# Pair weights of a feature-interaction tower: the upper half of the partitions loaded through a second DMA queue

### What is the reference?

```python
e = jnp.stack([tbl_0[ids[:, 0]], tbl_1[ids[:, 1]], ...], axis=1)      # 1024 x 32 x 64
p, q = e[:, ROW_IDX], e[:, COL_IDX]                                   # the 496 pairs i < j
z = jnp.einsum('bne,hne,bnh->bn', p, kernel, q)                       # kernel 64 x 496 x 64, the pair weights
h = jnp.concatenate([z, dense_ctx], axis=1)                           # 1024 x 512
h = jnp.maximum(h @ W_top1 + b_top1, 0.0)                             # 512 x 512
h = jnp.maximum(h @ W_top2 + b_top2, 0.0)                             # 512 x 256
y = h @ W_top3                                                        # 256 x 1
```

### Which lines change?

Before, SyncE issues both halves of every piece of the pair weights (partitions 0 to 63, then 64 to 127). After, SyncE issues only the lower halves, still behind the same waits on `emb_kept`. ScalarE issues the upper halves, all quads in one go at the start of its program, ahead of its first row sum and with no wait. TensorE waits for a semaphore of each queue in place of one. The rest of the diff rewrites the schedule as explicit lists (units, orders, places of the row sums and of the gathers, sizes of chunks) that are the same as the ones computed before.

```diff
+K_PIECES = [[(first, min(first + K_DMA, 2 * (k + 1) * (k + 1))) for first in range(2 * k * k, 2 * (k + 1) * (k + 1), K_DMA)]
+            for k in range(QUADS)]
...
         k_loaded = [sem(f"k_loaded{k}") for k in range(QUADS)]
+        k_loaded_below = [sem(f"k_loaded_below{k}") for k in range(QUADS)]
...
         @block.sync
...
             def load_k(k):
-                for first in range(2 * k * k, 2 * (k + 1) * (k + 1), K_DMA):
-                    last = min(first + K_DMA, 2 * (k + 1) * (k + 1))
-                    for s in range(2):
-                        sp.dma_start(k_sb[s * EMBED:(s + 1) * EMBED, first:last, :].rearrange("p n h -> p (n h)"),
-                                     k_blocks[:, (s * 2 * NPART + first) * P:(s * 2 * NPART + last) * P])\
-                          .then_inc(k_loaded[k], 16)
+                for first, last in K_PIECES[k]:
+                    sp.dma_start(k_sb[0:EMBED, first:last, :].rearrange("p n h -> p (n h)"),
+                                 k_blocks[:, first * P:last * P]).then_inc(k_loaded[k], 16)
...
-            for k in range(1, 4):
+            for k in range(1, K_FREE):
                 load_k(k)
-            for k in range(4, QUADS):
-                sp.wait_ge(emb_kept, k - 3)
+            for k in range(K_FREE, QUADS):
+                sp.wait_ge(emb_kept, k - K_FREE + 1)
                 load_k(k)
...
         @block.scalar
         def _(act):
+            def load_k(k):
+                for first, last in K_PIECES[k]:
+                    act.dma_start(k_sb[EMBED:P, first:last, :].rearrange("p n h -> p (n h)"),
+                                  k_blocks[:, (2 * NPART + first) * P:(2 * NPART + last) * P])\
+                       .then_inc(k_loaded_below[k], 16)
...
+            for k in range(QUADS):
+                load_k(k)
             for u in range(NUNIT):
...
                 if kind == "inner":
                     if q == 0:
-                        pe.wait_ge(k_loaded[k], 32 * -(-(4 * k + 2) // K_DMA))
+                        pe.wait_ge(k_loaded[k], 16 * len(K_PIECES[k]))
+                        pe.wait_ge(k_loaded_below[k], 16 * len(K_PIECES[k]))
```

More of the change, by code:

```diff
@@ L16 @@
 HIDDEN1, HIDDEN2 = 512, 256
[L17 to L20, removed]
 COUPLES = FIELDS // 2
 QUADS = FIELDS // 4
-NQUAD = CHUNKS * QUADS
 MT1, MT2 = HIDDEN1 // P, HIDDEN2 // P
 BANK = 512
+HALF = BANK // 2
 GROUPS = 4
+CHUNK_TILES = [2, 2, 2, 2]
+CHUNKS = len(CHUNK_TILES)
+TILES = sum(CHUNK_TILES)
+FIRST_TILE = [sum(CHUNK_TILES[:q]) for q in range(CHUNKS)]
+CHUNK_OF = [q for q in range(CHUNKS) for _ in range(CHUNK_TILES[q])]
+ROWS = [P * tiles for tiles in CHUNK_TILES]
+NQUAD = CHUNKS * QUADS
 def part_list():
@@ L41, with field_pairs @@
 NPART = len(PARTS)
-ORDER = ["", "ff", "bbbb", "fbffbf", "bbfbbbfb", "fffbffbfbb", "fbbffffbffbf", "bfffbffbfbffff"]
+OWN = [[n for n in range(NPART) if PARTS[n][0] == k] for k in range(QUADS)]
+BATCH_PAIRS = [0, 0, 2, 1, 3, 2, 2, 2]
+FIRSTS = [[OWN[k][1 + m * k + x] for x in range(0, k - 1, 2) for m in range(2)][:BATCH_PAIRS[k]] for k in range(QUADS)]
+FIRST_PARTS = [n for firsts in FIRSTS for n in firsts]
+def field_pairs(k):
+    parts = [n for n in OWN[k][1:] if n not in FIRST_PARTS and n - 1 not in FIRST_PARTS]
+    pairs, left = [], []
+    for n in parts:
+        if n + 1 in parts and PARTS[n + 1][1] == PARTS[n][1] and PARTS[n][2] % 4 == 0:
+            pairs.append((n, n + 1))
+        elif not any(n in pair for pair in pairs):
+            left.append(n)
+    pairs += [(left[i], left[i + 1]) for i in range(0, len(left), 2)]
+    return sorted(pairs)
@@ L50, in unit_list @@
+FIELD_PAIRS = [field_pairs(k) for k in range(QUADS)]
+SLOTTED = [n for k in range(QUADS) for n in [OWN[k][0]] + [n for pair in FIELD_PAIRS[k] for n in pair]]
+NS = len(SLOTTED)
+ORDERS = ['i0 i1 f1 f1 i2 b2 b2 b2 b2 i3 f3 b3 f3 f3 b3 f3 i4 b4 b4 f4 b4 b4 b4 f4 b4 i5 f5 f5 f5 b5 f5 f5 b5 f5 b5 b5 '
[7 rows of a table added]
 def unit_list():
     units = []
[L52 to L59, removed]
+    for q in range(CHUNKS):
+        halves = CHUNK_TILES[q] == 1
+        waiting = {}
+        for k in range(QUADS):
+            waiting["i", k] = [((OWN[k][0],), 0)]
+            waiting["f", k] = [(pair, 0) for pair in FIELD_PAIRS[k]] if halves \
+                else [((n,), 0) for pair in FIELD_PAIRS[k] for n in pair]
+            waiting["b", k] = [((n, n + 1), t) for n in FIRSTS[k] for t in range(CHUNK_TILES[q])]
+        for word in ORDERS[q].split():
+            parts, t = waiting[word[0], int(word[1])].pop(0)
+            units.append((q, {"i": "inner", "f": "fields", "b": "batch"}[word[0]], int(word[1]), parts, t))
+        assert not any(waiting.values())
@@ L78 @@
-VECTOR_SUMS = [q * NB + max(v for v in range(NB) if BATCHED[v] <= u) for q in range(CHUNKS) for u in SUM_UNITS[q]]
-POOL_SUMS = [q * NB + BATCHED.index(u) for q in range(CHUNKS) for u in POOL_UNITS[q]]
+NUNIT = len(UNITS)
+STARTS = [min(u for u in range(NUNIT) if UNITS[u][0] == q) for q in range(CHUNKS)] + [NUNIT]
+FIRST_OF = {(q, k): u for u, (q, kind, k, _, _) in enumerate(UNITS) if kind == "inner"}
+SUMMED = [u for u in range(NUNIT) if UNITS[u][1] != "batch"]
+BATCHED = [u for u in range(NUNIT) if UNITS[u][1] == "batch"]
@@ L80 @@
+SUM_INDEX = {u: a for a, u in enumerate(SUMMED)}
+BATCH_INDEX = {u: v for v, u in enumerate(BATCHED)}
+VECTOR_SUMS = {0: 5, 11: 27, 18: 46}
+POOL_SUMS = {24: 102, 39: 135, 42: 145, 48: 173, 63: 205, 66: 214, 72: 240, 80: 252, 86: 264, 89: 268, 91: 275, 94: 284}
 assert not set(VECTOR_SUMS) & set(POOL_SUMS)
@@ L83 @@
 BIL_RING, PROD_RING, ROWS_RING, IN_RING = 3, 8, 5, 4
[L85 to L89, removed]
+ZROWS_RING = 1
+GATHER_RING, GATHER_SETS = 4, 3
+SUM_GROUPS = [[4, 2, 4, 2, 2, 2, 2, 2, 2, 2, 2, 2, 2, 2, 4, 2, 2], [4, 2, 4, 2, 2, 2, 2, 2, 2, 2, 2, 2, 2, 2, 4, 2, 2],
+ [4, 2, 4, 2, 2, 2, 2, 2, 2, 2, 2, 2, 2, 2, 4, 2, 2], [4, 2, 4, 2, 2, 2, 2, 2, 2, 2, 2, 2, 2, 2, 4, 2, 2]]
 REDUCE_LAG = 3
+GROUP_LAGS = {}
+HEAD_UNITS = [[9, 14, 25, 57], [9, 14, 25, 57], [9, 14, 25, 57]]
+TRANSPOSE_LEAD = 2
+K_FREE = 4
 SUM_LAG = 2
@@ L123, in scalar_sums_before, with batched_before, gathers_before, slots_of @@
     return v - vector_sums_before(v) - pool_sums_before(v)
[L126 to L147, removed]
+def batched_before(u):
+    return sum(1 for x in BATCHED if x < u)
+def gathers_before(q):
+    return FIELDS * FIRST_TILE[q]
+def slots_of(u):
+    _, kind, _, parts, _ = UNITS[u]
+    if kind == "inner":
+        a = SLOTTED.index(parts[0])
+        return [2 * a, 2 * a + 1]
+    return [2 * SLOTTED.index(n) + s for n in parts for s in range(2)]
+def slot_row(slot):
+    s = slot % 64
+    return slot // 64, 32 * (s % 4) + 2 * (s // 4)
+GROUP_UNITS = []
+GROUP_CHUNK = []
+GROUP_PHASE = []
+for _q in range(CHUNKS):
+    _own = [u for u in SUMMED if UNITS[u][0] == _q]
+    assert sum(SUM_GROUPS[_q]) == len(_own)
+    for _n in SUM_GROUPS[_q]:
+        _group, _own = _own[:_n], _own[_n:]
+        _banks = {slot_row(slot)[0] for u in _group for slot in slots_of(u)}
+        assert len(_banks) == 1, (_q, _n)
+        GROUP_UNITS.append(_group)
+        GROUP_CHUNK.append(_q)
+        GROUP_PHASE.append(_banks.pop())
+NGROUP = len(GROUP_UNITS)
+GROUP_OF = {u: b for b in range(NGROUP) for u in GROUP_UNITS[b]}
+LAST_GROUP = {(GROUP_CHUNK[b], GROUP_PHASE[b]): b for b in range(NGROUP)}
+FIRST_GROUP = {(GROUP_CHUNK[b], GROUP_PHASE[b]): b for b in reversed(range(NGROUP))}
+GROUP_AT = [GROUP_UNITS[b][-1] + GROUP_LAGS.get(b, REDUCE_LAG) for b in range(NGROUP)]
+assert GROUP_AT == sorted(GROUP_AT)
+REDUCED_AT = {u: [b for b in range(NGROUP) if GROUP_AT[b] == u] for u in range(NUNIT)}
+WRITES = {}
+for _u in SUMMED:
+    for _slot in slots_of(_u):
+        _bank, _row = slot_row(_slot)
+        WRITES.setdefault((UNITS[_u][0], _bank, _row // 32), []).append(_slot)
 def block_list():
@@ L194, in z_row @@
             return 2 + half, row
-    u = [v for v in range(NU) if UNITS[v][:2] in (("inner", part), ("fields", part))][0]
-    a = summed_before(u)
-    if UNITS[u][0] == "fields":
+    a = SLOTTED.index(part)
+    if PARTS[part][1] is not None:
         bank, row = slot_row(2 * a + s)
@@ L213, in dense_of @@
 def dense_of(k, side):
-    bank, row = slot_row(2 * summed_before(FIRST_OF[k]) + 1)
+    bank, row = slot_row(2 * SLOTTED.index(OWN[k][0]) + 1)
     return FREE_ROWS.index((2 * bank + 1, row + side))
@@ L225, in transpose_unit @@
     q, k = divmod(n, QUADS)
-    first = q * NU + FIRST_OF[k]
-    return max(first - 2, q * NU + FIRST_OF[k - 1] + 1) if k else max(first - 2, 0)
+    first = FIRST_OF[q, k]
+    return max(first - TRANSPOSE_LEAD, FIRST_OF[q, k - 1] + 1) if k else max(first - TRANSPOSE_LEAD, 0)
 TRANSPOSED_AT = [[n for n in range(NQUAD) if transpose_unit(n) == u] for u in range(NUNIT)]
[L233 to L244, removed]
+PIECES = [["l1", "l2", "l3"] if tiles == 1 else ["l1a", "l1b", "l2", "l3"] for tiles in CHUNK_TILES]
+KEPT_BEFORE = {"l1": 0, "l1a": 0, "l1b": 2, "l2": 4, "l3": 6}
```

(205 more changed lines are left out.)

203 lines of the change are left out of this document (97 added, 106 removed), and 7 rows, old and new, of the table ORDERS.

### Where does the old version spend its time?

The page is one execution under the profiler, slowest core; times in us unless marked ns, Lnnn a source line. Parts: engine busy times, 40 slices in busy tenths (PEclk is TensorE's granted clock), DMA queues, the critical chain, the costliest instruction groups (busy, mean ns, idle before and its releaser), DMA issues.

```text
span 426.9 us, 9631 instructions
## 1 busy us (share of the span) xinstructions
PE 382.8 (90%) x2912; PEld 220.4 (52%) x2912; DVE 331.9 (78%) x360; ACT 324.5 (76%) x2626; POOL 282.3 (66%) x336
## 2 busy tenths in 40 slices
PE   0234899999989999999989999999989999999997
PEld 0113345454554656455655656455655656455656
DVE  1022999999988767999889767999889767999831
ACT  1000499999993999999953999999953999995731
POOL 5777777777774777667777877787777876063200
PEclk9999999999999999999999999999999999999999
DMA  4777893111110111101111111111111010000000
GB/s 119 147 169 158 198 262 83 29 26 30 26 29 12 24 29 27 28 12 24 22 29 29 20 26 30 26 20 25 21 30 27 20 28 15 2 2 1 2 2 0
DMA packets 13637, 19.29 MB, mean 45 GB/s; under 512 B 5584, under 2 KB 6928, under 8 KB 13584
## 3 DMA queue, kind: packets, MB, share of 16 engines
q1 hardware_dynamic: 5392, 10.27, 10.3%
q0 software_dynamic: 8192, 8.40, 9.8%
HBM read 18.65 MB, written 0.00 MB: 44 GB/s over the span
## 4 chain that ended last, share of the span: by engine, by line
PE 73%; ACT 9%; DVE 6%; POOL 5%; issue 4%; DMA 2%; DVEq 0%
PE bil L633 29%; PE bil L618 16%; PE z_ps L653 15%; ACT rows_prod L443 9%; POOL gathered L384 5%; PE side_ps L680 5%; PE side_ps L685 3%; DVE prod L526 2%; PE bil L601 2%; DMA gathered<-in_tbl,ids_sb 1%; PE bil L716 1%; DVE rows_prod L517 1%; PE z_ps L670 1%; PE bil L740 1%; DVE prod L533 1%
## 5 line engine op out<-in xcount | busy, mean ns | idle before, releaser
L443 ACT ACTIVATE rows_prod<-rows_prod 128x64 f32<-128x64 f32 x1296 | 309.6, 244 | 70.7 <-DVE rows_prod L517 70.5
L384 POOL DMA_INDIRECT gathered<-in_tbl,ids_sb x256 | 242.4, 947 | 79.4 <-issue 75.1
L443 ACT ACTIVATION_READ_ACCUMULATOR rows_prod<-rows_prod 128x1 f32 x1296 | 246.8, 190 | 0.0
L526 DVE TENSOR_TENSOR prod<-bil,emb 128x1024 f32<-128x1024 f32 x128 | 153.0, 1217 | 38.1 <-PE bil L633 37.7
L633 PE MATMUL bil<-emb,k_sb 64*128 64x256 f32 x1280 | 167.4, 393 | 6.9 <-DVE emb L505 5.3
L633 PEld LDWEIGHTS bil<-emb,k_sb 64*128 64x128 f32 x1280 | 119.9, 190 | 73.2 <-issue 29.3
L517 DVE TENSOR_TENSOR rows_prod<-bil,gathered 128x1024 f32<-128x1024 f32 x96 | 114.5, 1215 | 2.9 <-PE bil L618 2.6
L618 PE MATMUL bil<-k_sb,emb 64*128 64x512 f32 x384 | 96.4, 602 | 0.0
L653 PE MATMUL z_ps<-prod,sel_sb 128*32 128x512 f32 x576 | 82.5, 602 | 0.0
L402 POOL TENSOR_TENSOR rows_prod<-rows_prod 128x512 f32<-128x512 f32 (+4 forms) x60 | 36.4, 607 | 42.9 <-DVE rows_prod L517 39.0
L618 PEld LDWEIGHTS bil<-k_sb,emb 64*128 64x128 f32 x384 | 34.4, 187 | 23.7 <-DVE prod L526 12.5
(11 more groups left out here) (33 smaller groups left out, 80.4 us busy)
## 6 DMA issues: line engine op xcount, KB each, us to landing
k_sb<-in_k_blocks SPq DMA_DIRECT2D x24, 256.0 KB, 4.9
gathered<-in_tbl,ids_sb POOLq DMA_INDIRECT x256, 2.5
k_sb<-in_k_blocks SPq DMA_DIRECT2D x8, 192.0 KB, 5.8
inner<-in_dense_rows SPq DMA_DIRECT2D x64, 1.0 KB
w_sb<-in_w SPq DMA_DIRECT2D x1, 1024.0 KB
k_sb<-in_k_blocks SPq DMA_DIRECT2D x8, 64.0 KB, 4.6
w_sb<-in_w SPq DMA_DIRECT2D x1, 512.0 KB
ids_sb<-in_ids SPq DMA_DIRECT2D x1, 128.0 KB, 2.1
```

Of the source, the lines that this page charges most:

```text
L384: pool.indirect_dma_start(gathered[:, q % 2, t, field * EMBED:(field + 1) * EMBED], None, tables[field], bass.IndirectOffsetOnAxis(ap=ids_ ...
L443: last = act.activation(row, row, ACT.Copy, accum_out=z_rows[:, t, half, col:col + 1])
L526: dve.tensor_tensor(out, x_y[:, :, :], both.to_broadcast([P, 2, BANK]), ALU.mult)\
```

### How fast was the old version?

| what | before |
|---|---|
| time, median of three runs | 429.21 us (428.93 to 429.5) |
| the profiled execution, span | 426.9 us |
| TensorE busy | 382.8 us (90%) |
| VectorE, ScalarE, GpSimd busy | 331.9, 324.5, 282.3 us |
| TensorE idle for gathered rows, in the whole span | 33.8 us in 5 waits |
| longest of these waits | 18.2 us |
| DMA engines busy, 0 to 10, 10 to 20 and 20 to 30 us | 0.44, 0.77, 0.66 |
| DMA engines busy, 30 to 40, 40 to 50, 50 to 60 and 60 to 70 us | 0.77, 0.89, 0.93, 0.72 |
| DMA engines busy, 70 to 120 us | 0.13 to 0.14 |
| SyncE's DMA issues of pair weights | 40, from 1.2 to 54.3 us |
| granted TensorE clock | full throughout (1.00 in every stretch looked at, to 120 us) |

### Faster or slower?

Run time stayed within half a per cent, up by 0.29%.

The changed kernel takes 430.74 us (median of 18 runs) against 429.06 us before (18 runs): 1.0029 times as long, with a 95% interval of 1.0018 to 1.0041. One of the 18 runs was disturbed (799.6 us) and is left out of the ratio; the others lie between 428.35 and 431.36 us. The change makes the kernel slower, by about 1.2 us by the ratio and 1.7 us by the medians. The profiled executions span 426.9 us before and 429.4 us after.

A forecast was written before the change was run, and what follows sets the result against it. The prediction took gathers to bound the start and TensorE the rest from about 60 us. Quads 2 to 4 coming 1 to 2.5 us earlier gave 429.2 less about 1.7, 427.5 us, range 425.3 to 430.3.

The forecast's parts named there:

- That only the start is affected, and that the gathers set its pace: From about 60 us TensorE is busy nearly throughout; before, it idles 33.8 us for gathers, in five waits.
- That quads 0 and 1 come later and the idle time ahead of quad 2 absorbs it: Start: quads 0 and 1 land a few us later each; TensorE's 7.04 us idle ahead of quad 2 covers it.
- That the gain at quad 2 passes to the end, 1 to 2.5 us: Quads 2 to 4 come 1 to 2.5 us earlier; quad 2 releases ScalarE's 38.32 us of row sums.
- the waits at quads 3 and 4, 2.01 and 0.69 us, shrink with it: TensorE's idle waits for gathers at quads 3 and 4, 2.01 and 0.69 us, shrink with quad 2's gain.
- The way to the other side that was named: Weight queues alternate with gathers, backlog past 36 us, quad 2's last gather 9 us, end 432 us; slower over 0.2%: 0.19.

The follow-up runs named there:

- the four experiments: Layer weights issued later in the changed kernel, 426.77 us, and in the kernel before, 429.15; changed kernel with extra TensorE products, 428.80, with one queue again, 429.10.

### Why was the prediction wrong?

The prediction was 427.5 us, with a range of 425.3 to 430.3 us; measured were 430.74 us, on the other side of the time before.

A quad is four of the 32 fields; the gathered rows of eight quads are awaited in turn.

The main cause: the split lets SyncE issue the 1.5 MB of layer weights 5.8 us earlier (49.11 in place of 54.90 us), beside the gathers of quad 4. These land no sooner than before, while TensorE is ready for them 3 us sooner. TensorE then idles 4.02 us for them in place of 0.69, its clock falls to 1.2 GHz, half of its full 2.4, and the work from quad 4 to quad 5 takes 14.25 us in place of 11.39. With the layer weights issued 5.2 us later, behind the dense rows of quads 4 to 7, the changed kernel took 426.77 us; with the idle TensorE kept busy by unused products, 428.80 us.

- **That only the start is affected, and that the gathers set its pace: right.** Quad 5 starts 2.99 us later in the changed kernel (72.22 against 69.23 us), and its span is 2.5 us longer at the end (429.4 against 426.9 us): behind the start the loss only shrinks a little.
- **That quads 0 and 1 come later and the idle time ahead of quad 2 absorbs it: right.** Quad 0 came 1.8 us later, quad 1 3.5 us later (31.20 against 27.70), and of the 7.04 us of idle time ahead of quad 2, 0.40 were left. The median time of a gather to its landing rose from 4.4 to 7.8 us in the first 50 us. The Trainium skill, "DMA: Bandwidth & Descriptors", section "Issuing engines are not separate DMA queues", says that the transfers of all issuing engines run on the same 16 DMA engines and interleave. The trace agrees: loads from ScalarE's queue slowed GpSimd's gathers by these 3.4 us.
- **That the gain at quad 2 passes to the end, 1 to 2.5 us: right as a mechanism, and lost in this kernel.** Quad 2 came 2.98 us earlier, quad 3 3.20 us, more than forecast: the last gather of quad 2 was to take 3.5 to 5 us in place of 6.23, and from its issue at 32.22 us to TensorE's start at 35.36 it was 3.14 us. With the layer weights issued later, ScalarE's row sums started at 45.87 in place of 48.51 us, and the kernel took 426.77 us, 2.3 us less than before.
- **That "the waits at quads 3 and 4, 2.01 and 0.69 us, shrink with it": the step that failed.** They became 2.58 and 4.02 us. The prediction counted what the split takes away from the DMA engines (half of the gated pair weights) and not what stands behind those weights in SyncE's list. The layer weights have no wait of their own; when SyncE got through its list sooner, they came forward too. The last gather of quad 4 was issued at GpSimd's pace at the same time in both kernels (52.09 and 52.19 us), and TensorE started 5.75 us after it before and 5.78 us in the changed kernel; with the layer weights issued later it was 3.09 us, and the wait at quad 4 was 1.20 us.
- **TensorE's clock was left out: a cost put at nothing.** The prediction took an idle TensorE to cost its idle time and no more. The longer wait ahead of quad 4 only ate the 3 us gained, since quad 4 started at 57.97 against 57.84 us; what made the kernel slower than before is the half clock behind it. The Trainium skill, "TensorE: Matmul & The Clock Gate", section "HAM oscillation — how this bites in real kernels", describes this chain: a wait for a DMA lets the clock fall, and the products behind it pay. The trace agrees, with a granted clock of 0.50 from 58 to 64 us and 2.86 us lost on what took 11.39 us before.
- **The way to the other side that was named did not happen.** The prediction had the two weight queues slow the last gather of quad 2 to 9 us and the kernel end at 432 us; quad 2 came early. The kernel ended on that side by another way, two quads on.

### What carries over to other kernels?

When a transfer moves to another queue, read what stands behind it in the old queue's list: everything there without a wait of its own comes forward too, and it can land on a transfer that someone waits for. A large load that nobody needs yet, as the layer weights here (used from 138.9 us on in the kernel before), is worth a place in the list that is tied to progress. And a longer wait of TensorE is to be priced twice, once as idle time and once for the work behind it, should the clock fall; the trace shows the second by the same rows taking twice as long.

### What did the runs show of the hardware that was not expected?

In the changed kernel the clock fell in a TensorE wait of 4.02 us (quad 4); waits of 2.58 us in the same kernel and of 2.01 us in the kernel before, each at quad 3, left it at full speed. The changed kernel's 17 runs between 428.35 and 431.36 us have a mean granted clock of 0.991 to 0.995, and the profiled runs of the kernel before and of the four experiments have 1.000.

The kernel before seems to suffer the same, now and then. Of its 25 runs beside the experiments, the two slowest (430.27 and 430.58 us) have a mean clock of 0.995, and the others (428.28 to 429.6 us) 0.996 or more. With the layer weights issued later in the kernel before, three of ten runs took 430.42 to 430.75 us at 0.990 to 0.995. These runs have no trace, so that the place where their clock fell is not shown. By these means the clock falls in a few runs of the kernel before and in every run of the changed one.

The granted clock in the records is not the whole story, and the table's "full throughout" for the kernel before holds only for the records. They read 1.00 from the first microsecond in both kernels, and yet in both the first products of quad 0 run at about half speed: in the kernel before, the same eight records (64x256) take 2.08 us at 19.75 us and 1.14 us at 53.96 us. The eight transposes of a quad are a handy sign: in the kernel before 0.69 us at quads 0 to 2 and 0.46 us from quad 3 on; in the changed kernel 0.69 us again at quad 4.
